# The last batch of a cross-attention phase in two halves of its rows, and a new order of that phase

**Trace summary.** How to read it: one execution, slowest core, us unless ns; L and a number is a source line. 1 busy time by engine, 2 the same in 40 slices (tenths; PEclk the granted TensorE clock), 3 DMA queues, 4 the chain that set the end, 5 groups by cost and what they waited for, 6 DMA issues and landing times.

```text
span 192.3 us, 4773 instructions
## 1 busy us (share of the span) xinstructions
PE 176.7 (92%) x1495; PEld 131.1 (68%) x1495; DVE 135.7 (71%) x399; ACT 117.4 (61%) x292; POOL 140.7 (73%) x278
## 2 busy tenths in 40 slices
PE   0798879999999999999999976999998999999993
PEld 0435567778876777777878755732665699888992
DVE  2668958797877887869786634637527999979850
ACT  2235357796779858776977562236413876765871
POOL 4488969879789986899276695305957869687983
PEclk9999999999999999999999997599999999999999
DMA  4839968999990000000000000000000000201113
GB/s 108 239 101 366 362 152 262 346 349 335 367 311 14 0 3 2 3 0 3 0 3 0 2 5 0 0 3 0 3 0 0 0 27 32 84 29 59 55 56 111
DMA packets 19675, 18.25 MB, mean 95 GB/s; under 512 B 1289, under 2 KB 15458, under 8 KB 19650
## 3 DMA queue, kind: packets, MB, share of 16 engines
q1 hardware_dynamic: 18802, 17.35, 28.7%
q10 hardware_dynamic: 848, 0.59, 1.4%
HBM read 15.84 MB, written 2.10 MB: 93 GB/s over the span
## 4 chain that ended last, share of the span: by engine, by line
PE 75%; POOL 11%; DVE 3%; issue 3%; DMA 3%; ACT 2%; ACTq 1%; POOLq 0%; DVEq 0%
PE ps L1131 11%; PE ps L1203 8%; PE ps L1372 6%; PE ps L1418 5%; PE ps L1241 4%; PE ps L1310 4%; PE ps L1184 4%; PE ps L1141 4%; PE ps L1164 3%; PE ps L1154 3%; PE ps L1406 3%; DMA X<-in_L_attn_x_dram 3%; PE ps L1395 2%; PE ps L1195 2%; PE ps L1174 2%
## 5 line engine op out<-in xcount | busy, mean ns | idle before, releaser
L1131 PE MATMUL ps<-Wproj,xnT 128*128 128x512 f32 x64 | 32.5, 633 | 1.0 <-ACT Wproj L544 0.5
L508 POOL TENSOR_TENSOR Wgs<-Wgs,W2s 128x256 f32<-128x256 f32 x31 | 18.7, 628 | 1.5 <-DVE W2s L1030 1.5
L1131 PEld LDWEIGHTS ps<-Wproj,xnT 128*128 128x128 f32 x64 | 11.4, 198 | 10.0 <-issue 8.6
L1418 PE MATMUL ps<-W1s,W2s 128*128 128x128 f32 x128 | 17.3, 279 | 0.7 <-ACT W2s L705 0.7
L1418 PEld LDWEIGHTS ps<-W1s,W2s 128*128 128x128 f32 x128 | 15.8, 191 | 2.2 <-ACT W2s L705 1.8
L1203 PE MATMUL ps<-XN2T,Ad 128*128 128x256 f32 x64 | 16.7, 384 | 0.1
L439 POOL TENSOR_SCALAR xn<-X,nm,rs 128x127 f32<-128x127 f32 x32 | 14.8, 471 | 1.5
L517 POOL TENSOR_TENSOR W2s<-W2s,X 128x256 f32<-128x256 f32 x15 | 10.8, 728 | 6.3 <-ACT W2s L711 3.3
L577 ACT ACTIVATE pr<-ps,nmax 128x256 f32<-128x256 f32 x32 | 14.9, 475 | 0.3 <-DVE nmax L888 0.2
L584 ACT ACTIVATE sq<-ps 128x512 f32<-128x512 f32 x16 | 9.6, 597 | 8.5 <-PE ps L1131 8.1
L849 DVE TENSOR_REDUCE ss<-sq 128x64 f32<-128x512 f32 x16 | 10.9, 682 | 5.3 <-ACT sq L584 5.0
(11 more groups left out here) (189 smaller groups left out, 487.8 us busy)
## 6 DMA issues: line engine op xcount, KB each, us to landing
W1s<-in_L_ffn_e_W_dram SPq DMA_DIRECT2D x4, 1024.0 KB, 8.1
Wgs<-in_L_ffn_e_Wg_dram SPq DMA_DIRECT2D x4, 1024.0 KB, 8.3
W2s<-in_L_ffn_e_W_dram SPq DMA_DIRECT2D x16, 256.0 KB, 8.3
out_dram<-W2s SPq DMA_DIRECT2D x16, 128.0 KB, 1.7
X<-in_L_attn_x_dram SPq DMA_DIRECT2D x3, 512.0 KB, 6.1
X<-in_L_attn_x_dram ACTq DMA_DIRECT2D x2, 128.0 KB, 2.5
X<-in_L_attn_x_dram ACTq DMA_DIRECT2D x1, 256.0 KB, 5.2
W<-in_L_ffn_e_b_dram SPq DMA_DIRECT2D x3, 32.0 KB, 1.8
```

What stands on the lines that cost most here:

```text
L508: last = pool.tensor_tensor(heads(at[:, k, j * HS:(j + 1) * HS], S), heads(ep[:, k, j * HS:(j + 1) * HS], S), over(rsm[:, k, j * H:(j + 1) ...
L1131: last = pe.matmul(banks(b)[:, j, :], xnT[:, k, j * P:(j + 1) * P], Wproj[:, :], start=True, stop=True)
L1418: last = pe.matmul(ps[:, 6 + b % 2, j * P:(j + 1) * P], atT[:, b % RING, hf, j * P:(j + 1) * P], VWs[:, hf, b, :], start=(hf == 0), stop=( ...
```

**Starting point.**

| | before |
|---|---|
| median of 3 runs | 193.84 us (192.6 to 194.18) |
| the profiled execution | 194.13 us, span 192.3 us |
| PE busy | 176.7 us (92%) |
| POOL busy | 140.7 us (73%) |
| DVE busy | 135.7 us (71%) |
| ACT busy | 117.4 us (61%) |
| chain that ended last | PE 75%, POOL 11%, DVE 3%, issue 3%, DMA 3% |

**Computes.**

```python
def _mha(q, k, v, Wq, bq, Wk, bk, Wv, bv, Wo, bo):      # H = 16 heads, dh = 8
    qh = (q @ Wq + bq).reshape(Bq, Lq, H, dh)
    kh = (k @ Wk + bk).reshape(Bq, -1, H, dh)
    vh = (v @ Wv + bv).reshape(Bq, -1, H, dh)
    scores = jnp.einsum('bqhd,bkhd->bhqk', qh, kh) / jnp.asarray(np.sqrt(dh), q.dtype)
    attn = jax.nn.softmax(scores, axis=-1)
    out = jnp.einsum('bhqk,bkhd->bqhd', attn, vh).reshape(Bq, Lq, Dm)
    return out @ Wo + bo
...
# x is 16 batches x 256 rows x 128; o holds the 16 slots of each batch
out = _mha(x, o, o, c_Wq, c_bq, c_Wk, c_bk, c_Wv, c_bv, c_Wo, c_bo)
return out
...
x = x + _L0_ffn_ref(_layernorm(x, axis=-1), ...)
```

**Modification.** Batch 15 passes from the maxima to the store in two halves (j = 0, 1), each with operations of its own on half the columns. Its turned halves go to banks 5 and 0 and its products to banks 7 and 1. The maxima, differences, sums and inverses of both halves stay on VectorE and the exponentials on ScalarE; GpSimd scales the first half (before it was VectorE) and VectorE the second; each half has a copy, two products, an addition and a store of its own. Besides, the lists of calls of phase 2 are in a new order on all engines, for all batches.

```diff
...
 RING = 4
 VSET = NB // 4
 
-BY_DVE = (15,)
-
-
-def done(b, on_dve):
-
-    return sum((n in BY_DVE) == on_dve for n in range(b + 1))
-
+K15 = (NB - 1) % RING
+BANK_TT, BANK_OP = (5, 0), (7, 1)
 
 
 def build(nc, x, a_Wq, a_bq, a_Wk, a_bk, a_Wv, a_bv, a_Wo, a_bo, R, slot, d_Wq, d_Wk, d_Wv, d_Wo,
...
             load_experts(8)
             load_experts(12)
 
-            for b in range(NB):
-                on_dve = b in BY_DVE
-                sp.wait_ge(ob_dve if on_dve else ob_pool, done(b, on_dve))
+            for b in range(NB - 1):
+                sp.wait_ge(ob_pool, b + 1)
                 sp.dma_start(out_rows[:, b, :], ob[:, b % RING, :]).then_inc(stored[b % RING], 16)
+            for j in range(2):
+                sp.wait_ge(ob_dve, j + 1)
+                half = slice(j * P, (j + 1) * P)
+                sp.dma_start(out_rows[:, NB - 1, half], ob[:, K15, half]).then_inc(stored[K15], 16)
             for k in range(RING):
-                sp.wait_ge(stored[k], 16 * NB // RING)
+                sp.wait_ge(stored[k], 16 * (NB // RING + (k == K15)))
 
         @block.gpsimd
         def _(pool):
...
                 k = b % RING
                 wait(pool, rsm_ok, b + 1)
                 wait(pool, tt_ok, b - RING + 1)
-
-                for j in (0, 1) if b < NB - 1 else (1,):
+                for j in range(2):
                     last = pool.tensor_tensor(heads(at[:, k, j * HS:(j + 1) * HS], S),
                                               heads(ep[:, k, j * HS:(j + 1) * HS], S),
                                               over(rsm[:, k, j * H:(j + 1) * H], S), ALU.mult)
                 last.then_inc(at_ok, 1)
 
+            def scale_half(j):
+
+                pool.wait_ge(rsm_ok, NB + j)
+                pool.wait_ge(tt_ok, NB - RING)
+                half = slice(j * HS, (j + 1) * HS)
+                pool.tensor_tensor(heads(at[:, K15, half], S), heads(ep[:, K15, half], S),
+                                   over(rsm[:, K15, j * H:(j + 1) * H], S), ALU.mult).then_inc(at_ok, 1)
+
             def add_kept(b):
 
-                wait(pool, oc_ok, done(b, False))
+                wait(pool, oc_ok, b + 1)
                 wait(pool, stored[b % RING], (b // RING) * 16, NB * 16)
                 pool.tensor_tensor(ob[:, b % RING, :], oc[:, b % RING, :], X[:, b, :], ALU.add).then_inc(ob_pool, 1)
 
...
+            spread_keys(1); pack_keys(0); spread_keys(2); spread_keys(3); pack_keys(1); pack_values(0)
+            pack_values(1); scale2(0); pack_values(2); scale2(1); scale2(2); pack_values(3); add_kept(0); scale2(3)
+            add_kept(1); scale2(4); scale2(5); add_kept(2); add_kept(3); scale2(6); add_kept(4); scale2(7)
+            add_kept(5); scale2(8); scale2(9); add_kept(6); scale2(10); add_kept(7); scale2(11); add_kept(8)
+            scale2(12); add_kept(9); add_kept(10); scale2(13); scale2(14); add_kept(11); add_kept(12); scale_half(0)
+            add_kept(13); add_kept(14)
 
         @block.scalar
         def _(sc):
...
                 wait(sc, sm_ok, b - RING + 1)
                 sc.activation(ep[:, k, :], sx[:, k, :], ACT.Exp).then_inc(ep_ok, 1)
 
+            def exp_half(j):
+                half = slice(j * HS, (j + 1) * HS)
+                sc.wait_ge(sx_ok, NB + j)
+                sc.wait_ge(at_ok, NB - RING)
+                sc.wait_ge(sm_ok, NB - RING)
+                sc.activation(ep[:, K15, half], sx[:, K15, half], ACT.Exp).then_inc(ep_ok, 1)
+
+            def keep_at_half(j):
+                sc.wait_ge(tt_ok, NB + j)
+                sc.wait_ge(op_ok, NB - RING)
+                sc.activation(atT[:, K15, :, j * P:(j + 1) * P],
+                              ps[:, BANK_TT[j], 0:2 * P].rearrange("p (h t) -> p h t", h=2),
+                              ACT.Copy).then_inc(atT_ok, 1)
+
             def keep_at(b):
                 wait(sc, tt_ok, b + 1)
                 wait(sc, op_ok, b - RING + 1)
...
 
             def keep_outputs(b):
                 wait(sc, op_ok, b + 1)
-                wait(sc, ob_pool, done(b - RING, False))
+                wait(sc, ob_pool, b - RING + 1)
                 sc.activation(oc[:, b % RING, :], ps[:, 6 + b % 2, 0:NT], ACT.Copy).then_inc(oc_ok, 1)
 
...
+            keep_keys(); keep_values(); exp2(0); keep_key_weights(0); keep_key_weights(1); exp2(1)
+            keep_key_weights(2); keep_key_weights(3); exp2(2); exp2(3); keep_value_rows(0); keep_at(0); exp2(4)
+            keep_value_rows(1); keep_at(1); keep_outputs(0); exp2(5); keep_value_rows(2); keep_outputs(1)
+            keep_at(2); keep_at(3); exp2(6); keep_outputs(2); exp2(7); keep_outputs(3); keep_at(4); exp2(8)
+            keep_at(5); keep_outputs(4); exp2(9); keep_outputs(5); keep_at(6); keep_value_rows(3); exp2(10)
+            keep_outputs(6); keep_at(7); exp2(11); keep_outputs(7); keep_at(8); exp2(12); keep_outputs(8)
+            keep_at(9); keep_at(10); keep_outputs(9); exp2(13); keep_outputs(10); exp2(14); keep_at(11); keep_at(12)
+            keep_outputs(11); exp_half(0); keep_at(13); keep_outputs(12); keep_at(14); exp_half(1); keep_outputs(13)
+            keep_outputs(14); keep_at_half(0); keep_at_half(1)
 
         @block.vector
         def _(ve):
...
                 wait(ve, at_ok, b - RING + 1)
                 ve.reciprocal(rsm[:, k, :], sm[:, k, :]).then_inc(rsm_ok, 1)
 
-            def scale_last():
-
-                k = (NB - 1) % RING
-                wait(ve, rsm_ok, NB)
-                wait(ve, tt_ok, NB - RING)
-                ve.tensor_tensor(heads(at[:, k, 0:HS], S), heads(ep[:, k, 0:HS], S), over(rsm[:, k, 0:H], S),
-                                 ALU.mult).then_inc(at_last, 1)
-
-            def add_rows(b):
-                wait(ve, op_ok, b + 1)
-                wait(ve, stored[b % RING], (b // RING) * 16, NB * 16)
-                ve.tensor_tensor(ob[:, b % RING, :], ps[:, 6 + b % 2, 0:NT], X[:, b, :], ALU.add).then_inc(ob_dve, 1)
+            def maxima_half(j):
+                ve.wait_ge(sp_ok, NB)
+                ve.tensor_reduce(mx[:, K15, j * H:(j + 1) * H], heads(ps[:, 3, j * HS:(j + 1) * HS], S), AX.X,
+                                 ALU.max).then_inc(mx_ok, 1)
+
+            def shift_half(j):
+                ve.wait_ge(mx_ok, NB + j)
+                ve.wait_ge(ep_ok, NB - RING)
+                half = slice(j * HS, (j + 1) * HS)
+                ve.tensor_tensor(heads(sx[:, K15, half], S), heads(ps[:, 3, half], S),
+                                 over(mx[:, K15, j * H:(j + 1) * H], S), ALU.subtract).then_inc(sx_ok, 1)
+
+            def sums_half(j):
+                ve.wait_ge(ep_ok, NB + j)
+                ve.wait_ge(rsm_ok, NB - RING)
+                ve.tensor_reduce(sm[:, K15, j * H:(j + 1) * H], heads(ep[:, K15, j * HS:(j + 1) * HS], S), AX.X,
+                                 ALU.add).then_inc(sm_ok, 1)
+
+            def norms_half(j):
+                ve.wait_ge(sm_ok, NB + j)
+                ve.wait_ge(at_ok, NB - RING)
+                ve.reciprocal(rsm[:, K15, j * H:(j + 1) * H], sm[:, K15, j * H:(j + 1) * H]).then_inc(rsm_ok, 1)
+
+            def scale_half(j):
+
+                ve.wait_ge(rsm_ok, NB + j)
+                ve.wait_ge(tt_ok, NB - RING)
+                half = slice(j * HS, (j + 1) * HS)
+                ve.tensor_tensor(heads(at[:, K15, half], S), heads(ep[:, K15, half], S),
+                                 over(rsm[:, K15, j * H:(j + 1) * H], S), ALU.mult).then_inc(at_last, 1)
+
+            def add_rows_half(j):
+                ve.wait_ge(op_ok, NB + j)
+                ve.wait_ge(stored[K15], 16 * (NB // RING - 1))
+                half = slice(j * P, (j + 1) * P)
+                ve.tensor_tensor(ob[:, K15, half], ps[:, BANK_OP[j], 0:P], X[:, NB - 1, half], ALU.add).then_inc(ob_dve, 1)
 
             ve.wait_ge(xcbo_ok, NB)
...
+            first_keys(); maxima2(0); shift2(0); maxima2(1); shift2(1); sums2(0); maxima2(2); shift2(2); maxima2(3)
+            shift2(3); norms2(0); maxima2(4); shift2(4); sums2(1); norms2(1); sums2(2); sums2(3); norms2(2)
+            maxima2(5); shift2(5); maxima2(6); norms2(3); sums2(4); shift2(6); norms2(4); maxima2(7); shift2(7)
+            sums2(5); norms2(5); maxima2(8); shift2(8); sums2(6); norms2(6); maxima2(9); shift2(9); sums2(7)
+            norms2(7); maxima2(10); sums2(8); norms2(8); shift2(10); sums2(9); norms2(9); maxima2(11); sums2(10)
+            norms2(10); shift2(11); maxima2(12); shift2(12); sums2(11); norms2(11); sums2(12); norms2(12)
+            maxima2(13); shift2(13); maxima2(14); shift2(14); sums2(13); norms2(13); sums2(14); norms2(14)
+            maxima_half(0); shift_half(0); sums_half(0); norms_half(0); maxima_half(1); shift_half(1); sums_half(1)
+            norms_half(1); scale_half(1); add_rows_half(0); add_rows_half(1)
 
         @block.tensor
         def _(pe):
...
 
             def turn_at(b):
                 wait(pe, at_ok, b + 1)
-                if b == NB - 1:
-                    pe.wait_ge(at_last, 1)
```

(46 more changed lines are left out.)

**Estimate beforehand.** Phase 2 was taken to be bound by TensorE until its last batch. Tail 1.1 + phase start 0.3 = 1.4 us, less some slips: 193.84 - 1.2 = 192.6 us, between 191.0 and 194.4.

**After the run.** New time over old: 0.9955, so close to no change.

| | before | after |
|---|---|---|
| median of 12 runs | 194.0 us (192.6 to 194.6) | 192.99 us (191.94 to 193.54) |
| ratio, 95% interval | | 0.9955 (0.9934 to 0.9975) |
| the profiled execution | 194.13 us, span 192.3 us | 193.14 us, span 191.3 us |

A forecast was written before the change was run, and what follows sets the result against it.

The forecast's parts named there:

- TensorE is full until the last batch: Phase 2 up to its last batch: TensorE bounds it, busy 10.00 of 10.00 us, so reordering can't shorten that part.
- 1.1 us out of the last steps: Tail of 5.1 us, batch 15 passing alone between engines: halves overlap and shorten its steps, taking out about 1.1 us.
- The softmax in halves "should just be hidden": Batch 15's softmax on VectorE: some 4.2 us in a row, hidden under about 4.8 us of TensorE work behind the last scores.
- 0.3 us at the start of the phase: Start of phase 2: scores of batch 5 fill PE's wait before the first value weights, worth about 0.3 us.
- The strongest way to the other side: Early value weights and batch 15's half softmax, behind ScalarE copies, hold PE up 3 to 4 us: 196 us; over 1% slower: 0.09.
- the slips: Where the halves arrive just late: a loss that brings the 1.4 us won down to 1.2 us.

**Why the prediction was right on the whole, and which steps missed.**

The forecast was 192.6 us (191.0 to 194.4), 1.2 us under the three runs before, most likely within 1%; 192.99 us was measured, 0.45% faster than before.

**The main cause.** The gain comes from the shorter passage of the last batch, in which each engine waits for the one ahead of it. From the turn of batch 15 (now of its second half) to the end of the span it took 5.12 us before and 4.02 us after, 1.10 us less. Part of it is given back, since the second half's turn starts 0.31 us later after the start of phase 2 than the whole batch's turn did. The sum, 0.79 us, is what phase 2 got shorter in the traces (47.37 to 46.58 us); the runs show 0.87 us by the ratio, and 0.94 to 1.04 us between runs at the same granted clock.

With the new order alone, batch 15 whole, the passage stayed at 5.22 us and the time at 1.0002 of before. With the halves alone in the old order the passage fell to 3.96 us, but the second half came 0.69 us late, and phase 2 got only 0.47 us shorter; over all runs that is a ratio of 0.9987, not told from 1, but at the same granted clock (0.98) the mean fell from 194.19 to 193.52 us. So the halves are the cause, and the order adds about 0.3 us to them (0.32 us in the traces, 0.37 us in the runs at that clock): with the order batch 14's products end 0.22 us earlier, and the second half follows them sooner.

**TensorE is full until the last batch: right.** Between 160 and 170 us it was busy 10.00 of 10.00 us before and after, at the full granted clock, and a new order alone moved the end of batch 14's products by 0.21 us. That a new order can't shorten the full stretch at all did not quite hold, as told under the start of the phase.

**1.1 us out of the last steps: right in size where the second half is on time.** The steps became what the rows of the 128x256 forms led one to expect: copy 0.38 instead of 0.60, last addition 0.29 instead of 0.42, and the first half's products under the second half's copy. From the second half's turn on, the passage is 1.10 us shorter. But the forecast counted both turns, from the end of batch 14's products; from there it is 0.57 us shorter (4.63 instead of 5.20 us), and most of what is missing is the wait told next. With the halves interleaved, where that wait is gone, it is 0.95 us shorter (4.25 us).

**The softmax in halves "should just be hidden": this step missed.** It was put at 4.2 us in a row on VectorE, waits for the exponentials included, against 4.8 us of TensorE work behind the last scores. In the trace it began at 182.36 us, 0.27 us after the last scores (182.09 us), since VectorE still had batch 14's inverses to form, and its last scaling ended at 187.23 us: 4.87 us, against 4.58 us of TensorE work. The nine operations come to 3.32 us by their rows (0.25 to 0.42 us each, with the scaling at 0.42), so the forecast left about 0.9 us for the two waits; they took 0.57 and 0.61 us. Besides, the scaling took 0.69 instead of 0.42 us beside an addition of GpSimd. So TensorE idled 0.39 us ahead of the second turn, where the forecast allowed 0.2 us for halves that come late, and from the end of batch 14's products to the end of the span it was 4.63 us where the forecast implied 4.0 us (5.1 less 1.1).

The chains around that wait are nearly equal, so shortening one of them handed the wait to another. With the halves interleaved on VectorE and the second exponential moved up on ScalarE, the wait vanished; but the copy of batch 13 then came later on ScalarE, TensorE's weight loads waited 0.37 us there, and the last addition ended where it had (44.53 against 44.51 us after the start of phase 2). With GpSimd's additions held back the scaling fell to 0.42 us and the last addition came 0.26 us earlier, but the stores of the halves left SyncE 0.24 us later, behind batch 14's, and the span ended 0.18 us later (one trace).

**0.3 us at the start of the phase: the size about right, the place wrong.** The scores of batch 5 were to fill a wait of TensorE ahead of the first value weights. The value weights started 8.33 us after the first scores of the phase, 0.52 us later than before: the chain there runs through VectorE's maxima and differences, on which the scores of batch 5 wait for their bank until 152.02 us. Work of 0.86 us instead of 0.44 us was done by then, so at that point about 0.1 us was lost, not 0.3 gained. By the end of batch 14's products the new order was 0.22 us ahead (41.95 against 42.17 us, and 41.96 with the order alone). It was won behind the start of the first value weights, where TensorE shows no gap in either order: from there to the end of batch 14's products it is busy 34.36 of 34.36 us before and 33.62 of 33.62 us after, 0.74 us less, of which 0.42 us is the work that moved ahead. Why the rest, 0.32 us, takes less time in the new order stays open, so that 0.22 us came near 0.3 us is luck.

**The strongest way to the other side** (the early value weights and the half softmax hold TensorE up 3 to 4 us) did not come about: between 153 and 186.7 us TensorE was busy 33.70 of 33.70 us.

**The sum.** In the forecast's own terms 1.1 us became 0.57 us and 0.3 us became 0.22 us: 0.79 us in the traces, against 1.2 us with the slips taken off. The way of the gain was right, and its size in the traces was two thirds of the forecast.

**What to carry to other kernels.**

Once the engine that bounds a kernel is full, what is left is mainly the last tile's passage through all engines; cutting that tile in two shortens the steps behind the last wait (here 5.12 to 4.02 us), but only if the second half is ready when the full engine runs dry. Count that arrival with the waits for the other engine inside the row and with what stands ahead of it in each engine's fixed order. Where several chains end within a few tenths of a microsecond, a shorter one hands the wait to the next (copies on ScalarE, stores on SyncE), so follow all of them before reordering one.

**What the runs showed of the hardware.**

In these traces VectorE and GpSimd slowed each other where a scaling of VectorE with two inputs in SBUF met an addition or scaling of GpSimd, and the one that began later paid. In the kernel before, VectorE's scaling began at 186.22 us and took 0.42 us, GpSimd's at 186.26 us took 0.86 us instead of about 0.62; after the change GpSimd's addition began at 186.22 us, and VectorE's scaling at 186.54 us took 0.69 us; with the halves in the old order, where an addition of GpSimd had begun at 186.76 us, the scaling at 186.94 us took 0.84 us, and with the additions held back it took 0.42 us. The Trainium skill, page "SBUF — State Buffer", section "Who interferes with whom", says that a VectorE instruction with two SBUF inputs contends with a GpSimd instruction that reads SBUF, and that "Issue order, not op shape, decides who blocks"; these traces agree. By the Trainium skill, the same page, section "Summary: rules for kernel authors", the second to issue is fully blocked until the first finishes. After the change GpSimd's addition is recorded to 186.95 us, which with 0.42 us behind it would end the scaling at 187.37 us; it ended at 187.23 us. With the halves in the old order the addition is recorded to 187.50 us and the scaling ended at 187.78 us. So in both the block ended 0.14 us before the recorded end of the addition.
